# Graph attention with residual layer norm: where the layer-norm statistics of a pair stand among VectorE's residual sums

### What is the reference?

```python
output = jnp.einsum('bni,io->bno', feature, weight)
q = jnp.einsum('bni,io->bno', feature, wq)
k = jnp.einsum('bni,io->bno', feature, wk)
alpha = jnp.einsum('bno,bmo->bnm', q, k)
alpha = jnp.maximum(alpha, 0.0) * (graph != 0).astype(alpha.dtype)
alpha = jax.nn.softmax(alpha, axis=1)
attended = jnp.einsum('bnm,bmo->bno', alpha, output)
y = x + attended
m, v = y.mean(-1, keepdims=True), y.var(-1, keepdims=True)
out = (y - m) / jnp.sqrt(v + 1e-5)
```

### Which lines change?

In even pairs from 2 on, the four statistics of pair j-2 move. Before, all eight residual sums (with one low part, T2, among them) stood first, two statistics followed them, and the other two stood later, behind the low part T3 and the sum for C22 (`second_diagonal`). After, each of pair j-2's four sums is followed by the statistics of the same block, and then come the four sums of pair j-1. The statistics wait for the semaphore that their own block's sum raises (`added[b]`). Nothing is added or left out, and odd pairs are as before.

```diff
                 if burst:
+
                     for b in BLOCKS:
                         residual_add(j - 2, b)
+                        residual_stats(j - 2, b)
                     residual_add(j - 1, C22)
                     pair_lo(j + 1, OP_T2)
                     residual_add(j - 1, C11)
                     residual_add(j - 1, C21)
                     residual_add(j - 1, C12)
-                    residual_stats(j - 2, C11)
-                    residual_stats(j - 2, C22)
                 elif two:
...
                 if burst:
-                    residual_stats(j - 2, C21)
                     variance(j - 2, 0, 4 * j - 5)
-                    residual_stats(j - 2, C12)
                     variance(j - 2, 1, 4 * j - 4)
```

### Where does the old version spend its time?

The page is one execution under the profiler, slowest core; times in us unless marked ns, Lnnn a source line. Parts: engine busy times, 40 slices in busy tenths (PEclk is TensorE's granted clock), DMA queues, the critical chain, the costliest instruction groups (busy, mean ns, idle before and its releaser), DMA issues.

```text
span 1437.3 us, 21042 instructions
## 1 busy us (share of the span) xinstructions
PE 1426.9 (99%) x8280; PEld 1151.6 (80%) x8280; DVE 898.1 (62%) x1328; ACT 548.2 (38%) x851; POOL 398.0 (28%) x296
## 2 busy tenths in 40 slices
PE   9999999999999999999999999999999999999997
PEld 7888888888888888888888777787777778777775
DVE  7986363644536364453787766666776666677665
ACT  5645131332413233241353343444434344443433
POOL 0004040220404022040454332342333234243321
PEclk9999999999999999999999999999999999999999
DMA  8100310303131030313434245553444555444443
GB/s 293 66 1 30 117 46 1 132 30 118 45 112 50 2 132 30 118 45 104 147 90 127 83 131 179 178 178 129 144 139 133 179 178 172 129 148 142 131 150 147
DMA packets 137842, 161.82 MB, mean 113 GB/s; under 512 B 83856, under 2 KB 85904, under 8 KB 137744
## 3 DMA queue, kind: packets, MB, share of 16 engines
q1 hardware_dynamic: 137744, 160.47, 33.9%
HBM read 124.78 MB, written 35.65 MB: 112 GB/s over the span
## 4 chain that ended last, share of the span: by engine, by line
PE 99%; DMA 0%; ACT 0%; issue 0%; DVE 0%; SPq 0%; DVEq 0%
PE psum L393 30%; PE psum L394 30%; PE psum L395 30%; PE psum L466 4%; PE psum L495 4%; DMA wb<-wk_t 0%; ACT rows L773 0%; SPq L254 0%; ACT rows L840 0%; DVE rows L849 0%; DVE mr L846 0%; ACT mr L635 0%; SPq L257 0%; DVE shift L1121 0%; DVE stats L1107 0%
## 5 line engine op out<-in xcount | busy, mean ns | idle before, releaser
L393 PE MATMUL psum<-mc,vop 128*128 128x512 f32 x896 | 351.0, 392 | 0.0
L393 PE MATMUL psum<-op,mc 128*128 128x512 f32 x896 | 349.5, 390 | 0.0
L394 PE MATMUL psum<-mc,vop 128*128 128x512 f32 x896 | 349.1, 390 | 0.0
L395 PE MATMUL psum<-op,mc 128*128 128x512 f32 x896 | 348.6, 389 | 0.0
L394 PE MATMUL psum<-op,mc 128*128 128x512 f32 x896 | 348.6, 389 | 0.0
L395 PE MATMUL psum<-mc,vop 128*128 128x512 f32 x896 | 348.6, 389 | 0.0
L1237 POOL TENSOR_TENSOR op_raw<-xr 128x512 f32<-128x512 f32 x64 | 98.9, 1578 | 537.4 <-PE psum L395 537.4
L393 PEld LDWEIGHTS psum<-mc,vop 128*128 128x128 f32 x896 | 168.2, 188 | 48.9 <-issue 13.8
L395 PEld LDWEIGHTS psum<-mc,vop 128*128 128x128 f32 x896 | 168.2, 188 | 35.3
L393 PEld LDWEIGHTS psum<-op,mc 128*128 128x128 f32 x896 | 168.2, 188 | 35.2
L395 PEld LDWEIGHTS psum<-op,mc 128*128 128x128 f32 x896 | 168.2, 188 | 34.9
(11 more groups left out here) (83 smaller groups left out, 1517.6 us busy)
## 6 DMA issues: line engine op xcount, KB each, us to landing
xr<-x_t SPq DMA_DIRECT2D x128, 256.0 KB, 5.5
rows<-x SPq DMA_DIRECT2D x64, 512.0 KB, 4.5
out<-rows SPq DMA_DIRECT2D x63, 512.0 KB, 4.3
xp<-x_t SPq DMA_DIRECT2D x64, 256.0 KB, 3.1
xp<-x_t SPq DMA_DIRECT2D x128, 128.0 KB, 3.6
t_raw<-x_t SPq DMA_DIRECT2D x28, 256.0 KB, 3.2
wa<-wq_t SPq DMA_DIRECT2D x16, 256.0 KB, 6.9
wb<-wk_t SPq DMA_DIRECT2D x16, 256.0 KB, 6.9
```

What stands on the lines that cost most here:

```text
L393: nc.tensor.matmul(dst, left[0], right[0], start=first, stop=False, skip_group_check=chain)
L394: nc.tensor.matmul(dst, left[0], right[1], start=False, stop=False, skip_group_check=chain)
L395: return nc.tensor.matmul(dst, left[1], right[0], start=False, stop=last, skip_group_check=chain)
```

### What were the times without the change?

| What | Value |
|---|---|
| Time, median of 3 runs | 1439.22 us (1438.74 to 1440.17) |
| The profiled execution, its own time | 1439.06 us |
| Its span, first to last instruction | 1437.3 us |
| Mean granted TensorE clock | 0.998 |
| TensorE matmul busy | 1426.9 us (99%) |
| TensorE weight load busy | 1151.6 us (80%) |
| VectorE busy | 898.1 us (62%) |
| ScalarE busy | 548.2 us (38%) |
| GpSimd busy | 398.0 us (28%) |

### Faster or slower?

The kernel now needs 0.92% more time.

| | Before | After |
|---|---|---|
| Time, median | 1438.98 us | 1452.12 us |
| Lowest to highest | 1438.44 to 1440.17 | 1452.01 to 1452.35 |
| The profiled execution, its own time | 1439.06 us | 1452.17 us |
| Its span | 1437.3 us | 1450.4 us |
| Mean granted TensorE clock | 0.998 | 0.998 |

The changed kernel is slower: ratio 1.0092, 95% interval 1.008 to 1.0104, or 13.1 us.

What follows compares the result with a forecast made beforehand. The prediction took TensorE to bound the kernel: product 4 starting 0.9 us late in 15 even pairs adds 13.5 us to 1439.2 us. It gave 1452.5 us, 0.9% slower, range 1446.5 to 1456.5 us.

Steps and rivals of the forecast that it cites:

- TensorE bounds the kernel: Whole kernel: TensorE makes up 99% of the chain that ended last, so any hold-up in the pairs adds to the time.
- The wait that counts: Even pairs: TensorE's product 4 waits for VectorE's sum of pair j-1's C22 block, which was early by 2.2 us before.
- A sum and the statistic that waits for it: VectorE, pair j-2: 0.69 + 0.04 + 0.60 = 1.33 us each, four take 5.3 us; C22 sum ends at 1144.6.
- TensorE needs 0.25 us: Between C22 sum and product 4: seeing the semaphore and loading weights, 0.25 us together; product 4 starts 0.9 us late.
- VectorE catches up behind the burst: VectorE after the C22 sum: two statistics are gone there, products 5 and 6 cover its lag; TensorE regains no time.
- The way to end not slower: Closer overlap or earlier burst puts the fifth sum before product 4: 1439.2 us; chance within 0.2% 0.05, faster 0.02.
- the 13.5 us of the prediction: Total loss: product 4 starts 0.9 us late in 15 even pairs, 2 to 30, which makes 13.5 us.

### Why was the prediction right?

The main cause of the 13.1 us: the change made one sum on VectorE late, and TensorE, which sets the time, waits for that sum. In each even pair from 2 on VectorE adds the eight attended blocks of two pairs to their rows, four and four; this stretch is called the burst here, and it starts with the first of these sums. Close behind, TensorE's half-size product of the value matmul (product 4) writes PSUM bank 3, which holds the attended C22 block of the second pair until VectorE has added it to its rows. The change put the four statistics of the first pair ahead of that sum. With only this sum moved up behind the first two statistics, and everything behind it on VectorE left as late as in the changed kernel, the kernel took 1438.56 us, against 1438.79 before and 1452.12 with the change. With one more instruction, a low part that stood right behind the sum, put ahead of it, so that only this sum came 0.60 us later, it took 1461.18 us.

Point by point, the prediction said:

- TensorE bounds the kernel, so any wait in the pairs goes straight into the time. Right. The trace of the changed kernel has 15 waits at product 4 where the one before had none, and the bursts, one in each of 15 even pairs, are 42.83 us apart instead of 41.94. Fifteen times 0.89 us is 13.4 us; the first burst came 0.3 us earlier in that execution. None of the loss was given back.
- The wait that counts is product 4's for the second pair's C22 sum, which had 2.2 us to spare. Right: before the change the sum ended 3.08 us behind the start of the burst, and the product started at 5.30. TensorE takes 0.11 us to start behind the sum's end, so 2.1 us could be used.
- A sum and the statistic that waits for it take 1.33 us, four of them 5.3 us, and the C22 sum ends 5.96 us behind the burst's start. Measured: 1.32, 5.29 and 5.96 us. The term that a count of instructions would miss is the 0.12 to 0.13 us that a statistic loses by waiting for the sum just ahead. With the first pair's four sums first and its four statistics behind them the kernel took 1444.76 us, 7.4 us less, though the same eight instructions stood ahead of the C22 sum. The prediction took this gap from another pair of instructions of the trace, 0.04 us from the end of one to the start of the next, and that carried over.
- TensorE needs 0.25 us to see the semaphore and load weights. Measured 0.23 us, but not where it was thought: 0.11 us from the end of the sum to the matmul's start, and 0.12 us more because the twelve matmuls of the product take 2.84 us instead of 2.72, most of it between the first and the second (0.30 us instead of 0.22). No full weight load of 0.19 us stood ahead of the first matmul, and the slower product was not foreseen. That the two together came so close to 0.25 us was luck.
- VectorE catches up behind the burst, and its lag there costs nothing. Right: with the C22 sum alone moved up, the next sum that TensorE needs (that for C22, behind product 5) started 8.88 us behind the burst's start instead of 8.22, and no time was lost.
- The way to end not slower, a closer overlap or an earlier start of the burst, did not come about: all 15 bursts started 2.40 us ahead of product 3, before and after, since they wait for the first attend.
- Added to 1439.2 us, the 13.5 us of the prediction make 1452.7 us; it gave 1452.5 us. The slip of 0.2 us is small beside the 13.1 us measured.

Put together for one burst: four statistics add 2.37 us to the sum's end at 0.60 us apiece, which eats the 2.1 us to spare and 0.26 more. The waits for the sums ahead add 0.51 us, and the slower product 0.12 us. That is 0.89 us. With the C22 sum behind only three statistics the kernel took 1441.19 us: the fourth statistic with its wait brings the other 10.9 us, as the first three fit almost wholly into the 2.1 us.

### What carries over to other kernels?

On an engine that is 62% busy, order still matters: before work is moved ahead of something, find which of the instructions behind it frees a buffer that the bounding engine waits for, and measure how early that one comes (here 2.2 us), not how idle the engine is. Free the buffers of the bounding engine first, and put work that nobody waits for behind. When such work is interleaved, an instruction right behind the one whose result it needs costs more than the same instruction a few places later; count 0.72 instead of 0.60 us here.

### What did the runs show of the hardware?

- A wait of TensorE costs more than its length. With product 4 due 5.30 us behind the burst's start and started at 5.34 or 5.35 (three statistics ahead of the C22 sum), a burst took 0.13 to 0.18 us longer, and in every run where it started late, by 0.05 or by 1.4 us, the product took 2.80 to 2.85 us instead of 2.72. In the waiting case the weight load is recorded only 0.03 us ahead of its matmul (1151.54 and 1151.57), and in the kernel before it stood one matmul ahead (1143.71 and 1143.94). The Trainium skill, page TensorE: Matmul & The Clock Gate, section Step-by-step: what each phase is for, says that weight loads are pulled ahead of matmuls that are still running; the traces agree, and a load behind a wait has no such cover. That this is the whole of the 0.12 us was not tested.
- The idle time that the profile gives is smaller than the loss: 9.2 us in 15 waits (0.61 us each), where the starts of successive matmuls show a delay of 0.77 us at each, since the record of a matmul (0.39 us) is longer than the 0.23 us that it costs. With the 0.12 us of the slower product it is 15 x 0.89 = 13.4 us. The Trainium skill, page Perfetto Trace Analysis, section Tensor Engine Instruction (MATMUL, LD_WEIGHTS), says that the profiler estimates the end of a matmul. The traces fit that: the records overlap. Read starts, not ends.
- On VectorE a sum or a statistic of 128x512 costs 0.60 us behind one that it does not wait for, and 0.71 to 0.72 us behind the one whose result it waits for. Raising a semaphore costs nothing that can be seen (four sums that raise one each take 2.48 us together).
